# Node updates of a graph network: TensorE's products moved within and between the steps

### What is the reference?

```python
q, k, v = (xp @ Wq + bq), (xp @ Wk + bk), (xp @ Wv + bv)        # 8 heads of 16
att = clip(einsum('ehd,ehd->eh', q[dst], k[src]) / scale)
alpha = exp(att - m[dst]) / (sum over the edges of dst)
aggr = segment_sum(v[src] * alpha, dst)
x = x + (aggr @ Wo + bo)
h = gelu(layernorm(x) @ W1 + b1)                                # 128 -> 512
x = x + (h @ W2 + b2)                                           # 512 -> 128
```

### What does the change do?

Five things change. TensorE's stages of an update move to gap 0, ahead of the round's sums (the attention part's transposes of the normalised output, `xt`, stay in gap 1). The transposes of the aggregate (`aggt`) and the output product (`o`) go one round later, and so do the ScalarE moves that follow them. The four up products are issued together in gap 0 of their round, not two in each gap. The down products stand in gap 0, with the wait for the last GELU move. The first layer norm's chain on VectorE starts three gaps later, at (5, 2) for (4, 8), and one wait is added before the q, k and v products, for the next update's move `x`.

```diff
         SLOT = {"sums": UPDATE_SLOT, "x1": 2,
-                "aggt": 2, "aggt_sb": 2, "o": 3, "x": 3, "stats0": 5, "z0": 6,
+                "aggt": 3, "aggt_sb": 3, "o": 4, "x": 4, "stats0": 5, "z0": 6,
                 "zt": 7, "zt_sb": 7, "up": 8, "up_sb": 8,
                 "down": 9, "y": 9, "keep": 10, "stats1": 10, "z1": 11,
...
-               "stats0": (SLOT["x"] + 1, 8), "stats1": (SLOT["y"] + 1, 4),
+               "stats0": (SLOT["stats0"], 2), "stats1": (SLOT["y"] + 1, 4),
...
-            def up(u, gap):
-                for k in range(gap * UPS // 2, (gap + 1) * UPS // 2):
+            def up(u):
+                for k in range(UPS):
                     pe.matmul(u.chunk(k), w_up[l][:, k * P:(k + 1) * P], u["t"], start=True, stop=True).then_inc(u.sem("pe"), 1)
...
             def project(u, gap):
 
+                if gap == 0 and u.b == 0 and not (isinstance(u.j, int) and u.j == UPDATE_UNITS[0] - 1):
+                    pe.wait_ge(*Updated(u.l, u.j + 1, None, u.b).done("act", "x"))
                 for t in range(gap, min(gap + 1, u.t)):
...
             def stages(r, u, gap):
-                if r == SLOT["up"]:
-                    if gap == 0:
-                        pe.wait_ge(*u.done("act", "zt_sb"))
-                    up(u, gap)
                 if r == SLOT["qkv"] and u.more:
...
-                if r == SLOT["down"] and gap == 0:
-                    pe.wait_ge(*u.done("act", "up_sb1"))
-                    if not u.more:
-                        pe.wait_ge(*u.moved("x1"))
-                    rows_ahead(u, rows_l[l][0:1, 1, :], *([u["x"]] if u.more else [u["x"], u["x1"]]))
-                if gap == 0:
+                if r == SLOT["xt"] and u.more and gap == 1:
+                    pe.wait_ge(*u.done("act", "z1"))
+                    transposes(u, u["zn"], 1)
+                if gap:
                     return
                 if r == SLOT["aggt"]:
...
                     transposes(u, u["z"], 0)
+                if r == SLOT["up"]:
+                    pe.wait_ge(*u.done("act", "zt_sb"))
+                    up(u)
                 if r == SLOT["down"]:
+                    pe.wait_ge(*u.done("act", "up_sb1"))
+                    if not u.more:
+                        pe.wait_ge(*u.moved("x1"))
+                    rows_ahead(u, rows_l[l][0:1, 1, :], *([u["x"]] if u.more else [u["x"], u["x1"]]))
                     pe.wait_ge(*u.done("act", f"up_sb{UPS - 1}"))
                     down(u).then_inc(u.sem("pe"), 1)
-                if r == SLOT["xt"] and u.more:
-                    pe.wait_ge(*u.done("act", "z1"))
-                    transposes(u, u["zn"], 1)
             return stages
```

### What does the profiler show before the change?

One profiled execution on the slowest core, in us unless ns is written; L12 is line 12 of the kernel. 1 busy time (PEld: TensorE's weight loads), 2 busy tenths in 40 slices (PEclk: granted clock), 3 DMA queues, 4 the chain that ended last, 5 costly groups with the idle time before them and its releaser, 6 DMA issues. The chain is left out here.

```text
span 3503.4 us, 60681 instructions
## 1 busy us (share of the span) xinstructions
PE 2374.2 (68%) x13853; PEld 2048.3 (58%) x13854; DVE 1968.9 (56%) x7060; ACT 1757.3 (50%) x4889; POOL 1810.0 (52%) x1967
## 2 busy tenths in 40 slices
PE   7989774656666676767676755666756666666667
PEld 7988333556555565656565535565655555555566
DVE  7888682555555555555455624555554554554555
ACT  6765652445455455545455434354544455445454
POOL 5653555555554555545455335555555555555551
PEclk9999785678788777877778766677878878788788
DMA  7866232222222222222222122223222222222221
GB/s 213 254 207 188 88 109 84 77 77 82 85 86 81 81 84 81 83 81 79 81 78 84 59 70 74 76 83 89 82 76 83 77 83 80 80 81 80 79 78 37
DMA packets 186625, 326.72 MB, mean 93 GB/s; under 512 B 38934, under 2 KB 100435, under 8 KB 186336
## 3 DMA queue, kind: packets, MB, share of 16 engines
q0 software_dynamic: 80208, 216.22, 21.1%
q1 hardware_dynamic: 105248, 106.58, 9.7%
q10 hardware_dynamic: 880, 0.99, 0.1%
HBM read 291.29 MB, written 20.71 MB: 89 GB/s over the span
## 5 line engine op out<-in xcount | busy, mean ns | idle before, releaser
L2075 POOL DMA_INDIRECT arena<-kv_rows,idx_stage x1612 | 1529.4, 949 | 1381.4 <-DVE arena L2214 842.4
L2166 PE MATMUL bank<-arena 128*128 128x136 f32 x3328 | 698.5, 363 | 647.1 <-DVE aggregate L2206 589.5
L2206 DVE TENSOR_TENSOR aggregate<-bank,aggregate 128x136 f32 x1664 | 494.2, 297 | 1045.3 <-remote 864.3
L2166 PEld LDWEIGHTS bank<-arena 128*128 128x128 f32 x3328 | 607.2, 255 | 726.8 <-DVE aggregate L2206 463.8
L2157 PE MATMUL bank<-queries,arena 128*128 x3328 | 565.9, 325 | 137.3 <-ACT arena L2107 58.5
L2157 PEld LDWEIGHTS bank<-queries,arena 128*128 128x128 f32 x3328 | 524.6, 238 | 163.2 <-issue 159.9
L2107 ACT ACTIVATE arena<-bank 128x512 f32<-128x512 f32 x416 | 247.1, 594 | 670.1 <-remote 487.7
L2096 ACT ACTIVATE arena<-iota_n,at_negdst 128x128 f32<-128x128 f32 x1664 | 527.6, 395 | 3.7 <-DMA queries<-arena 1.9
L1853 ACT ACTIVATE arena<-bank 128x256 f32<-128x256 f32 (+1 forms) x225 | 85.1, 379 | 695.0 <-remote 428.5
L2234 DVE TENSOR_TENSOR arena<-bank,arena 128x512 f32<-128x512 f32 x416 | 284.7, 684 | 139.3 <-issue 58.4
L2142 PE MATMUL bank<-ident,arena 128*128 128x128 f32 x1664 | 325.9, 331 | 19.8 <-ACT arena L2101 16.9
(11 more groups left out here) (330 smaller groups left out, 2810.3 us busy)
## 6 DMA issues: line engine op xcount, KB each, us to landing
arena<-in_edge_attr_dram SPq DMA_DIRECT2D x244, 256.0 KB
arena<-kv_rows,idx_stage POOLq DMA_INDIRECT x1612
kv_rows<-arena SPq DMA_DIRECT2D x12, 512.0 KB, 3.8
kv_rows<-arena SPq DMA_DIRECT2D x24, 256.0 KB, 2.2
queries<-in_x_dram SPq DMA_DIRECT2D x12, 256.0 KB, 3.6
arena<-in_x_dram SPq DMA_DIRECT2D x12, 256.0 KB, 4.0
x_rows<-arena SPq DMA_DIRECT2D x12, 256.0 KB, 2.9
x_stream<-arena SPq DMA_DIRECT2D x12, 256.0 KB, 2.3
```

Of the source, the lines that this page charges most:

```text
L2075: pool.indirect_dma_start(kv[:, n, :], None, kv_dram[l], bass.IndirectOffsetOnAxis(idx_stage[:, half % 2, n:n + 1], 0)).then_inc(Z.kv_in[s ...
L2166: pe.matmul(sums_of(j), sel[:, r % SEL_SLOTS, j, :], msg[:, r % 2, j, :], start=True, stop=True).then_inc(Z.sum, 1)
L2206: dve.tensor_tensor(a, sums_of(j), a, ALU.add).then_inc(Z.added, 1)
```

### How fast was the old version?

| | |
|---|---|
| median of the runs | 3507.31 us |
| profiled execution, its own time | 3505.16 us |
| span of its profile | 3503.4 us |
| TensorE, products | 2374.2 us, 68% |
| VectorE | 1968.9 us, 56% |
| ScalarE | 1757.3 us, 50% |
| GpSimd | 1810.0 us, 52% |
| granted TensorE clock, mean | 0.795 |

### What was predicted before the run?

No engine was taken as full; a circle of waits paced the steps: TensorE sums, VectorE adds, TensorE may sum again. 3507 - 65 - 15 + 49 + 6 = 3482 us, range 3420 to 3560.

### Did it help?

Change in run time: +0.26%.

| | before | after |
|---|---|---|
| median, 42 runs of each | 3503.46 us (3486.79 to 3519.55) | 3512.03 us (3496.13 to 3528.63) |
| profiled execution, its own time | 3505.16 us | 3508.37 us |
| span of its profile | 3503.4 us | 3506.5 us |

The ratio is 1.0026, with a 95% interval of 1.0015 to 1.0037: slower by a quarter of a per cent. 3482 us, faster than before, was forecast; the time lies inside the range given, 3420 to 3560 us, but on the other side of the kernel before.

What follows compares the result with a forecast made beforehand.

Steps and rivals of the forecast that it cites:

- the transposes and the output product ahead of the sums cost perhaps 6 us, as they fit into waits: In node updates: aggregate transposes and output product, issued before TensorE's sums, add perhaps 6 us, fitting into TensorE's waits for adds.
- Taking away the ping-pong at the up products gives back 65 us: Up products waited 132.8 us for ScalarE's move of transposes; earlier transposes ready it sooner, returning half, 65 us.
- The down products ahead of the sums cost 49 us: In 50 node updates, 1.95 us of down products delay the sums, 98 us; half counted, 49 us, since TensorE mostly waits.
- ScalarE's waits at its moves are worth 15 us: ScalarE's waits at moves of products, 695.0 us, are long, but it has slack; shortening them was counted as 15 us.
- 3570 us, the down products land on the circle: Sums tightest in the TensorE-VectorE wait loop: every down product and GELU wait delays it, only 65 us return; slower, chance 0.37.

### Why was the prediction wrong?

**The main cause.** The change brings a gain and gives it back by the place of one product. That product is `o`, the output product of attention (four records in each node update), which the change puts ahead of the round's sums. With `o` alone moved back behind the sums of its round, all else of the change kept (but for one further wait that keeps its bank safe), the kernel took 3474.15 us against 3517.02 us of the changed kernel on the same chip: 43 us or 1.2%, more than the whole change moved. Beside the kernel before that is 0.9919 (0.9897 to 0.9942) against 1.0027 (1.0008 to 1.0046). So the slowdown hangs on this placement, inside the whole change; it is no price of `o` as such, as the part of the change at the aggregate alone, with `o` ahead of the sums too, took 3474.44 us, 0.9909 of the kernel before.

By which path the 43 us arise is not shown. The near explanation is that `o` waits for ScalarE to move the transposed aggregate, and that the sums stand behind it in TensorE's queue. TensorE's waits for a move at `o` did come to 105 us in 33 places after the change, 10 us before it, and none are left with `o` behind the sums. But the trace of the changed kernel does not bear out the rest: by its semaphore events, in 40 of the 46 rounds with `o` ahead of the sums the sums started within 0.3 us of VectorE's release, and 21 us in all is the most that `o` can have held them up there. In the update shown, `o` ended at 1374.17 and VectorE's add, which the sums needed, at 1374.43.

**The failed step: "the transposes and the output product ahead of the sums cost perhaps 6 us, as they fit into waits".** This term of the sum was mis-sized. Where 6 us was put, moving `o` alone was worth 43 us (3517.02 less 3474.15). The prediction counted the durations and gave the new order of waits no price. Behind the sums, `o` comes after products that themselves need an exponential which ScalarE does before the move; ahead of them TensorE can arrive at `o` before ScalarE has come to it.

**The rest of the sum came out by luck.** The other three terms, -65, -15 and +49 us, together say 31 us faster; the changed kernel with `o` put back was 34 us faster than the kernel before (3474.15 against 3507.83). The terms one by one were not borne out, as follows.

**"Taking away the ping-pong at the up products gives back 65 us": wrong.** The up products waited 132.8 us for ScalarE's move before the change, and the prediction took that for the price of TensorE and ScalarE handing work to each other. The trace says otherwise. Of 34 such waits over both attention passes (132.6 us), 33 (132.4 us) stand behind a move that had itself been waiting for a late signal of TensorE, and as a rule the product started 0.44 us after the move did. So the hand-over itself lasted about 15 us (33 times 0.44, an estimate); the rest is the wait for TensorE's own late results. After the change the wait still came to 100.9 us. With only the early transposes of the normalised rows and the four up products at once it fell to 69.2 us, and the kernel was slower, 1.0037 (1.0018 to 1.0056) times the one before; VectorE's wait for the sums had risen from 92.8 to 120.4 us. That this rise is the 0.4% was not isolated.

**"The down products ahead of the sums cost 49 us": not borne out in the time.** They do hold the sums up. In each of the 44 rounds concerned the changed kernel's sums started over 1 us after VectorE had released them, 143 us in all, against 54 us with the down products alone put back behind the sums. But that kernel was not faster: 1.0060 (1.0038 to 1.0083) times the one before, on a chip of its own, against 1.0026 and 1.0027 for the whole change on two others. So a late start of the sums has no fixed price either. ScalarE's move after the down products waited 69.3 us for them before the change, 25.0 us after it, and 80.3 us with them put back.

**"ScalarE's waits at its moves are worth 15 us": not shown.** The idle time ahead of the moves fell by 150 us (695.0 to 545.1), but that ahead of ScalarE's copy of the selections rose by 149 us (670.1 to 818.9): it was shifted, not saved.

**The rival, "3570 us, the down products land on the circle": the mechanism exists, not its size here.** Sixteen further products for each update, 1600 matmul records in all, cost 147 us ahead of the sums (1.0411, 1.0376 to 1.0447) and 80 us behind them (1.0236, 1.0202 to 1.0271). These added products were 1.8 times as dear ahead of the sums.

**What carries through all kernels is an idle time in which TensorE's results are late.** VectorE's add waited 815 us for a releaser that the profile does not name before the change and 826 us after it (700 to 3450 us; 869 us in a second trace of the changed kernel). The semaphore events of the trace name it: before the change, all of this time ended with the update that belongs to TensorE's sums, which came 5.1 us (median of 152) after the recorded end of the product. At 1633.05 us of the kernel before, VectorE and ScalarE both resumed after 6.25 and 5.78 us, although the records of the sums and transposes they needed had ended by 1628.3 us:

```profile
1627.88 0.38 PE L1779 MATMUL bank<-ident,arena 128*128 128x128 f32 x2
...
1633.05 0.30 DVE L2206 TENSOR_TENSOR aggregate<-bank,aggregate 128x136 f32 x1 [6.25 <-remote]
1633.13 0.38 ACT L1853 ACTIVATE arena<-bank 128x256 f32<-128x256 f32 x1 [5.78 <-remote]
...
1633.57 1.97 PE L1800 MATMUL bank<-arena,w_up 128*128 128x256 f32 x4 [4.20 <-ACT arena L1853]
```

The updates of the sums came at 1632.88 to 1633.01, that of the transposes at 1633.11. The last row is one of the waits that the prediction read as ping-pong: 4.20 us, of which 0.44 us lie behind the start of the move. The Trainium skill, Perfetto Trace Analysis, section "Tensor Engine Instruction (MATMUL, LD_WEIGHTS)", says that a matmul's end in the profile is estimated from its size and that the semaphore update follows once PSUM has acknowledged the writes. By that, the recorded end need not be when a waiter is released; the 4.8 us between the two here agrees with it in kind, and the page gives no size. What holds the results back stays open: with the spread at a fixed address and without its loads of tile numbers the idle time was 830.5 us, as before. The prediction did not allow for any of this.

**What stays open.** The parts do not add. The transposes of the aggregate and `o` a round later and ahead of the sums, alone, gave 0.9909, even with 76.7 us of the wait at `o`. With the early up products beside them, and the down products behind the sums, the kernel was 1.0060 times the one before, and the wait at `o` only 43.4 us. So the total of that wait is no measure of its price. With `o` moved back, VectorE's wait for late results was 710 us against 826 and 869 us with `o` ahead, but the fast kernel with the aggregate's part alone has 812 us, so this does not follow the time either. How the early up products of one update and `o` of the next one disturb each other was not tried.

### What carries over to other kernels?

Before a wait between two engines is priced, look at what the releaser itself was waiting for. Here TensorE waited 132.6 us for ScalarE's moves, and nearly all of it lay behind moves that were waiting for TensorE's late results. A total of such waits is no estimate of what removing it brings; here it was halved and the kernel grew slower. Do not price a product that is moved ahead of the critical one by its duration alone: the same `o`, a gap later, was worth 43 us. And measure the parts of a bundled change together with the rest as well as alone, since they need not add up.

### What did the runs show of the hardware that was not expected?

Waiters on TensorE's results were released together, several microseconds behind the modelled ends of the matmuls: 4.8 us in the case shown, and VectorE's total of such idle time was 710 to 869 us in the kernels with the original amount of work. What the profile calls an unknown releaser was TensorE's own update, come late. With 1600 further matmul records ahead of the sums the same kind of idle time was smaller, 562.4 us, while the named wait for the sums grew to 309.5 us:

```profile
DVE aggregate L2214 <- remote: 562.4, 120, 8.0
```

These extra products kept TensorE busy for 198.6 us and cost 147 us. Both numbers would fit if part of this work filled time that was idle before; that was not isolated.
